# Second block's second product as seven half-size products, with its first weight streamed for each group

## The chip, the cores and the metric

One Trainium2 chip, all 8 cores, the same program on each with one of the eight sequences of 4096 tokens. The time is the device time of the slowest core in microseconds, the median of several runs.

## The reference, cut to what matters

Two blocks follow each other, each as x + layernorm(block(layernorm(x))). The first is a gated attention with a feed-forward part and is not touched. The second is

```python
W1 = _compose_weight(fc1_logits, fc1_A, fc1_B)   # 1024 x 4096
W2 = _compose_weight(fc2_logits, fc2_A, fc2_B)   # 4096 x 1024
h = jax.nn.gelu(jnp.einsum('bsd,df->bsf', x, W1))
return jnp.einsum('bsf,fd->bsd', h, W2)
```

where a composed weight is the sum of 32 selected low-rank products. The product h W2, with its 4096 terms, is the second product that the change is about.

## The kernel before, in words

A core works through stages: attention over 32 tiles of 128 tokens, in whose gaps W1 of the second block is composed and stored in DRAM as `w1c_d`; the first block's feed-forward part (lines L743 and L757); the composition of W2 in 64 steps of 16 matmuls (L780), each evacuated by ACT (L1299) into `w2c_b`; then the second block, in 8 groups of 4 tiles.

During the composition of W2, SP loads all of W1 into SBUF (`w1c_b`, 64 KB a partition, eight loads, L398) and the first two groups' normalized activations by transposed loads (`xnT`, two buffers, L402; later groups at L410).

A group of the second block first makes the up products: 32 blocks of 8 matmuls (L796), a block being 128 of the 4096 hidden features by 512 tokens. The block goes to one of four PSUM banks `fcb` (psC's halves, psD, psE), and TensorE waits before block j for the gelu of block j - 4 (semaphore `s_ge`). ACT applies the gelu and writes bf16 to `gT` (L1316). Then the down products: for each of 4 tiles 32 terms by 2 halves of the 1024 columns, 64 matmuls into psA or psB in turn (L816, and L806 for the last tile, which does one half after the other). For each tile DVE takes the moments from PSUM (L825, L826, L828, L842), POOL makes the inverse deviation (L438, L440), ACT normalizes into `yo` (L1306; L1323 for the last tile's halves), DVE adds the residual `x1r` into `fo` (L1125; L1141), SP stores it (L421; L418) and loads the residual two tiles on (L423). POOL issues nothing but its two small operations in this stage. The order on every engine is the order in which the program text lists the work, and semaphore counters hold it together.

TensorE's loops as they stand:

```python
for g in range(NG):
    e.wait_ge(s_xnT[g % 2], 16 * (g // 2 + 1))
    for fb in range(32):
        ...
        for c in range(8):
            mm = e.matmul(fcb[j % 4], w1c_b[:, o:o + 128], xnT[g % 2][:, c * 512:(c + 1) * 512], ...)
        mm.then_inc(s_f3, 1)
    for i in range(4):
        for fb in range(32):
            for n in range(2):
                mm = e.matmul(psAB[u % 2][:, n * 512:(n + 1) * 512], gT[...], w2c_b[...], ...)
        mm.then_inc(s_y, 1)
```

## Time and profile before

| what | us |
|---|---|
| median of 3 runs | 2405.53 |
| lowest, highest | 2405.48, 2406.17 |
| the profiled execution's own time | 2406.65 |
| its span on the slowest core (core 5) | 2405.1 |
| spans of the eight cores | 2393.9 to 2405.1 |
| granted TensorE clock of the cores | 0.990 to 0.992 |
| second block, first to last matmul | 1509.55 to 2394.50 |

The span runs from the first to the last instruction of a core. A matmul's recorded time (379 ns for a 128x512 one) overlaps its neighbours; the distance from one start to the next is the pace. PE is TensorE, DVE is VectorE, ACT is ScalarE, POOL is GpSimd, SP issues transfers; a q behind a name means the queue of that engine.

### The profile page before, as it was taken

The numbers are of one execution on the slowest core, as the hardware profiler recorded it, in microseconds if no ns is written. First come the engines' busy times: TensorE is split into PE (matmuls) and PEld (weight loads), VectorE is DVE, ScalarE is ACT, GpSimd is POOL, SyncE is SP. The second block draws the span as 40 slices with busy tenths as digits, with TensorE's granted clock in tenths as the row PEclk, the third lists the DMA queues.
The fourth block names the chain that finished last, engine by engine and source line by source line (L and its number), as shares of the span: only waits on it lengthen the run. The fifth ranks groups of instructions, "written<-read, shape, count | busy, mean of one in ns | idle before, by whom it ended". The sixth has DMA issues, their size and how long they took to land.

```text
span 2405.1 us, 31250 instructions; the slowest of 8 cores (2393.9 to 2405.1 us)
## 1 busy us (share of the span) xinstructions
PE 2302.3 (96%) x11028; PEld 1052.2 (44%) x11028; DVE 957.3 (40%) x1601; ACT 742.3 (31%) x1020; POOL 376.6 (16%) x462
## 2 busy tenths in 40 slices
PE   2699999999999999999999999999999999999998
PEld 1244444444444444444444444444444444444443
DVE  5576666654766876786763000010101010010101
ACT  4553444421432443343253111303121221213030
POOL 1222222201232232233233110000000000000000
PEclk9799999999999999999999999999999999999999
DMA  7559667668744344344358665021102111111101
GB/s 230 132 176 169 142 147 153 135 149 213 229 147 117 110 140 136 106 122 142 94 149 239 118 122 105 18 70 36 71 18 71 36 53 52 36 53 36 53 18 53
DMA packets 134121, 264.36 MB, mean 110 GB/s; under 512 B 74321, under 2 KB 74449, under 8 KB 130513
## 3 DMA queue, kind: packets, MB, share of 16 engines
q1 hardware_dynamic: 117074, 191.06, 25.9%
q0 software_dynamic: 12288, 62.92, 14.9%
q10 hardware_dynamic: 4608, 8.39, 0.9%
q8 instruction: 92, 1.51, 0.3%
q14 instruction: 59, 0.48, 0.1%
HBM read 224.59 MB, written 79.69 MB: 127 GB/s over the span
## 4 chain that ended last, share of the span: by engine, by line
PE 86%; DVE 4%; issue 3%; ACT 3%; DMA 2%; POOL 1%; DVEq 0%; SPq 0%; ACTq 0%; POOLq 0%
PE psC L796 9%; PE psA L816 9%; PE psB L816 9%; PE psD L656 7%; PE psC L743 6%; PE psB L757 6%; PE psA L757 6%; PE psD L796 5%; PE psE L796 5%; PE psC L780 4%; PE psB L569 3%; PE psA L569 3%; PE psD L743 3%; PE psE L743 3%; PE psE L780 2%
## 5 line engine op out<-in xcount | busy, mean ns | idle before, releaser
L825 DVE BATCH_NORM_STATS2 st<-psA 128x6 f32<-128x512 f32 x16 | 11.2, 699 | 774.5 <-PE psA L816 774.5
L796 PE MATMUL psC<-xnT,w1c_b 128*128 128x512 bf16 x1024 | 231.5, 379 | 1.2 <-ACT w2c_b L1299 1.2
L816 PE MATMUL psA<-w2c_b,gT 128*128 128x512 bf16 x1024 | 223.6, 379 | 0.0
L438 POOL TENSOR_TENSOR mva<-mva,powc 128x1 f32<-128x1 f32 x64 | 48.8, 763 | 1115.3 <-DVE mva L842 1103.1
L816 PE MATMUL psB<-w2c_b,gT 128*128 128x512 bf16 x960 | 209.6, 379 | 0.0
L656 PE MATMUL psD<-blk,resw 128*128 128x512 bf16 x864 | 198.2, 383 | 7.2 <-DMA blk<-b1t,idxu 4.0
L743 PE MATMUL psC<-h2T,w1a_b 128*128 128x512 bf16 x768 | 173.6, 379 | 1.7 <-ACT wst L1197 1.3
L757 PE MATMUL psA<-w2a_b,mT 128*128 128x512 bf16 x768 | 168.4, 379 | 0.0
L757 PE MATMUL psB<-w2a_b,mT 128*128 128x512 bf16 x768 | 168.4, 379 | 0.0
L796 PEld LDWEIGHTS psC<-xnT,w1c_b 128*128 128x128 bf16 x1024 | 100.2, 98 | 122.2 <-issue 1.7
L816 PEld LDWEIGHTS psA<-w2c_b,gT 128*128 128x128 bf16 x1024 | 100.0, 98 | 121.0
L1104 DVE SCALAR_TENSOR_TENSOR prel<-prel 128x512 f32<-128x512 f32 x192 | 136.6, 725 | 32.5 <-ACT prel L1276 32.5
L816 PEld LDWEIGHTS psB<-w2c_b,gT 128*128 128x128 bf16 x960 | 94.1, 98 | 113.1
L1316 ACT ACTIVATE gT<-psC 128x512 bf16<-128x512 f32 x128 | 76.3, 597 | 211.5 <-PE psC L796 211.5
L656 PEld LDWEIGHTS psD<-blk,resw 128*128 128x128 bf16 x864 | 84.2, 98 | 108.4 <-issue 12.7
L569 PE MATMUL psA<-wv_b,hT 128*128 128x512 bf16 x512 | 120.9, 391 | 5.2 <-ACT wv_b L1162 5.2
L796 PE MATMUL psE<-xnT,w1c_b 128*128 128x512 bf16 x512 | 121.0, 379 | 0.0
L796 PE MATMUL psD<-xnT,w1c_b 128*128 128x512 bf16 x512 | 121.0, 379 | 0.0
L569 PE MATMUL psB<-wo_b,hT 128*128 128x512 bf16 x512 | 117.6, 383 | 3.4 <-ACT wo_b L1162 3.4
L743 PEld LDWEIGHTS psC<-h2T,w1a_b 128*128 128x128 bf16 x768 | 74.2, 98 | 95.1 <-issue 7.5
L757 PEld LDWEIGHTS psB<-w2a_b,mT 128*128 128x128 bf16 x768 | 75.2, 98 | 90.6
L757 PEld LDWEIGHTS psA<-w2a_b,mT 128*128 128x128 bf16 x768 | 75.1, 98 | 90.7
(181 smaller groups left out, 2888.8 us busy)
## 6 DMA issues: line engine op xcount, KB each, us to landing
xs<-x SPq DMA_DIRECT2D x32, 512.0 KB, 11.0
xb_scr<-xs SPq DMA_DIRECT2D x32, 512.0 KB, 7.5
xa<-xb_scr SPq DMA_DIRECT2D x32, 512.0 KB, 4.2
xr<-xb_scr SPq DMA_DIRECT2D x32, 512.0 KB, 3.6
xo<-x SPq DMA_DIRECT2D x32, 512.0 KB, 4.4
x_scr<-yb SPq DMA_DIRECT2D x32, 512.0 KB, 5.2
x1r<-x_scr SPq DMA_DIRECT2D x32, 512.0 KB, 4.0
out<-fo SPq DMA_DIRECT2D x31, 512.0 KB, 2.9
```

Source lines behind the costliest of these rows:

```text
L438: e.tensor_tensor(m[:, 3:4], m[:, 2:3], powc[:, 0:1], op=ALU.pow).then_inc(*po.up())
L569: mm = e.matmul(ps[:, n * 512:(n + 1) * 512], hT[t % HT][:, c * 128:(c + 1) * 128], w[:, c * 1024 + n * 512:c * 1024 + (n + 1) * 512], sta ...
L656: mm = e.matmul(cbank(j), resw[:, (i // 4) * 8192 + q * 512 + (i % 4) * 128:(i // 4) * 8192 + q * 512 + (i % 4 + 1) * 128], blk[n % 2][:, ...
L743: mm = e.matmul(fcb[j % 4], w1a_b[:, c * HA + fb * 128:c * HA + (fb + 1) * 128], h2T[g % 2][:, c * 512:(c + 1) * 512], start=(c == 0), sto ...
L757: mm = e.matmul(psAB[u % 2][:, n * 512:(n + 1) * 512], mT[:, fb * 512 + i * 128:fb * 512 + (i + 1) * 128], w2a_b[:, fb * 1024 + n * 512:fb ...
L780: mm = e.matmul(fcb[j % 4], blk2[n % 2][:, q * 512 + (fb % 4) * 128:q * 512 + (fb % 4 + 1) * 128], resw2[:, h * 8192 + q * 512:h * 8192 + ...
L796: mm = e.matmul(fcb[j % 4], w1c_b[:, o:o + 128], xnT[g % 2][:, c * 512:(c + 1) * 512], start=(c == 0), stop=(c == 7))
L816: mm = e.matmul(psAB[u % 2][:, n * 512:(n + 1) * 512], gT[:, fb * 512 + i * 128:fb * 512 + (i + 1) * 128], w2c_b[:, fb * 1024 + n * 512:fb ...
L825: v.bn_stats(st[p][:, 0:6], src[:, 0:512]).then_inc(*dv.up())
L1104: v.scalar_tensor_tensor(pr, pr, 0.01, pr, op0=ALU.mult, op1=ALU.max).then_inc(s_lk, 1)
L1316: a.activation(gT[:, fb * 512:(fb + 1) * 512], fcb[i % 4], AF.Gelu_apprx_tanh).then_inc(s_ge, 1)
```

## The change

The first 24 of the 32 blocks of hidden features (3072 of 4096 terms) are split into two halves of 12 blocks, the output's columns into two halves of 512, and a group's tiles are taken in pairs (t, t + 2). With A the 2 by 2 arrangement of gelu blocks (tile by half of the terms) and B that of W2 (half of the terms by half of the columns), the four output quarters are made from seven products of 12 matmuls and not from eight, with sums and differences of the blocks of A and B as operands. The remaining 8 blocks are multiplied plainly and added in PSUM.

- B's four combinations (`wT1` to `wT4`) are made once, by 12 DVE operations over 2048 columns, during the composition of W2.
- A's combinations are made for each group by DVE (`sums`, 6 times 4 operations of 128x512 bf16), after every fourth gelu block; the up products' blocks come in the order `ORD`, so that matching blocks of the halves are ready together.
- A pair of tiles uses four PSUM banks: the group's first pair the banks of the up products (psC, psD, psE), the second pair psA and psB. TensorE makes four products into four banks, ACT copies three of them to SBUF (`copies`), TensorE makes three more with the plain terms behind them in the same banks, and last the plain terms of the fourth bank. DVE combines (`combine`, 8 additions of 128x512 f32) and takes the moments from SBUF.
- `w1c_b` is gone, for want of room. SP reads W1 from DRAM for every group, in 16 pieces of 512 KB (128 partitions by 8 runs of 512 bytes) through four buffers `w1r`, each piece serving two blocks. `xnT` has one buffer.
- The output stores and the residual loads move from SP to POOL. The last tile is no longer handled in halves.

The core of the diff (the index of a tile in the output, constants and empty lines are partly left out):

```diff
+PP = 12
+HALVES = [(m + 3 * b, h) for m in range(3) for h in range(2) for b in range(2)] + [(6, 0), (6, 1), (7, 0), (7, 1)]
+ORD = [4 * n + 2 * h + b for n, h in HALVES for b in range(2)]
...
-    w2c_b = arena("w2c_b", 32 * D, BF16, 48)
...
-    w1c_b = arena("w1c_b", 8 * FF, BF16, 136)
-    gT = arena("gT", 32 * 512, BF16, 0)
-    xnT = [arena(f"xnT{p}", 8 * 512, BF16, 32 + 8 * p) for p in range(2)]
-    x1r = [arena(f"x1r{p}", D, F32, 112 + 4 * p) for p in range(2)]
-    yo = [arena(f"yo{p}", D, F32, 120 + 4 * p) for p in range(2)]
-    fo = [arena(f"fo{p}", D, F32, 128 + 4 * p) for p in range(2)]
+    w2o = [arena(f"w2o{i}", PP * 512, BF16, o) for i, o in enumerate((50, 62, 74, 86, 98, 136, 148))]
+    wB11, wB21, wB22, wT1, wT4, wT2, wT3 = w2o
+    w2pa = arena("w2pa", 5 * D, BF16, 110)
+    w2pb = arena("w2pb", 3 * D, BF16, 160)
...
+    gA = arena("gA", 7 * PP * 256, BF16, 0)
+    gA4 = gA.rearrange("p (s q t) -> p s q t", s=7, q=PP)
+    gP = arena("gP", 8 * 512, BF16, 42)
+    xnT = arena("xnT", 8 * 512, BF16, 166)
+    w1r = [arena(f"w1r{p}", 2048, BF16, 174 + 4 * p) for p in range(4)]
+    y3a = [arena(f"y3a{p}", D, F32, 120 + 4 * p) for p in range(2)]
+    y3b = [arena(f"y3b{p}", D, F32, 128 + 4 * p) for p in range(2)]
+    x1r = [arena(f"x1r{p}", D, F32, 190 + 4 * p) for p in range(2)]
+    u2t = arena("u2t", 512, F32, 198)
...
-                e.dma_start(w1c_b[:, n * 4096:(n + 1) * 4096], w1c_d[:, n * 4096:(n + 1) * 4096]).then_inc(s_w1c, 16)
-            for g in range(2):
-                if g == 0:
-                    e.wait_ge(s_cm2, 56)
-                e.dma_start_transpose(xnT[g].rearrange("p (c t) -> p c t", c=8),
-                                      xn_d[g * 512:(g + 1) * 512, :]).then_inc(s_xnT[g], 16)
-            e.wait_ge(s_cm2, 64)
-            for u in range(2):
-                e.dma_start(x1r[u], x1_d[u * 128:(u + 1) * 128, :]).then_inc(s_x1r[u], 16)
+            def load_w1(c):
+                n, h = HALVES[c % 16]
+                if c >= 4:
+                    e.wait_ge(s_f3, 2 * c - 6)
+                e.dma_start(w1r[c % 4].rearrange("p (c f) -> p c f", c=8),
+                            w1c_d[:, n * 4096:(n + 1) * 4096].rearrange("p (c f) -> p c f", c=8)[:, :, h * 256:(h + 1) * 256]
+                            ).then_inc(s_stg[c % 4], 16)
+            def load_xnT(g):
+                e.wait_ge(s_f3, 32 * g)
+                e.dma_start_transpose(xnT.rearrange("p (c t) -> p c t", c=8),
+                                      xn_d[g * 512:(g + 1) * 512, :]).then_inc(s_xnT, 16)
+            e.dma_start_transpose(xnT.rearrange("p (c t) -> p c t", c=8), xn_d[0:512, :]).then_inc(s_xnT, 16)
+            for c in range(4):
+                load_w1(c)
             for g in range(NG):
-                if g + 2 < NG:
-                    e.wait_ge(s_f3, 32 * (g + 1))
-                    e.dma_start_transpose(xnT[g % 2].rearrange("p (c t) -> p c t", c=8),
-                                          xn_d[(g + 2) * 512:(g + 3) * 512, :]).then_inc(s_xnT[g % 2], 16)
-                for i in range(4):
-                    u = 4 * g + i
-                    if u == NT - 1:
-                        for n in range(2):
-                            h = slice(512 * n, 512 * n + 512)
-                            e.wait_ge(s_out, u + 1 + n)
-                            e.dma_start(out_d[u * 128:(u + 1) * 128, h], fo[1][:, h]).then_inc(s_os[1], 16)
-                        break
-                    e.wait_ge(s_out, u + 1)
-                    e.dma_start(out_d[u * 128:(u + 1) * 128, :], fo[u % 2]).then_inc(s_os[u % 2], 16)
-                    if u + 2 < NT:
-                        e.dma_start(x1r[u % 2], x1_d[(u + 2) * 128:(u + 3) * 128, :]).then_inc(s_x1r[u % 2], 16)
-            for p in range(2):
-                e.wait_ge(s_os[p], 16 * (16 + p))
+                for c in range(16 * g + 4, 16 * g + 20):
...
+            def tile_of(v):
+                return 4 * (v // 4) + v // 2 % 2 + 2 * (v % 2)
+            def load_x1r(v):
+                t = tile_of(v)
+                e.dma_start(x1r[v % 2], x1_d[t * 128:(t + 1) * 128, :]).then_inc(s_x1r[v % 2], 16)
+            for p in range(2):
+                e.wait_ge(s_x1s[p], 16 * 16)
+            for v in range(2):
+                load_x1r(v)
+            for q in range(2 * NG):
+                for v in (2 * q, 2 * q + 1):
+                    rstd1(mv2[v % 2], s_var5, v + 1, s_rs5)
+                for v in (2 * q, 2 * q + 1):
+                    t = tile_of(v)
+                    e.wait_ge(s_out, v + 1)
+                    e.dma_start(out_d[t * 128:(t + 1) * 128, :], (y3a, y3b)[v % 2][q % 2]).then_inc(s_os[v % 2], 16)
+                    if v + 2 < NT:
+                        load_x1r(v + 2)
+            for p in range(2):
+                e.wait_ge(s_os[p], 16 * 16)
         @block.tensor
...
+            def up3(g):
+                e.wait_ge(s_xnT, 16 * (g + 1))
+                for a in range(32):
+                    j = g * 32 + a
+                    c = j // 2
+                    if a % 2 == 0:
+                        e.wait_ge(s_stg[c % 4], 16 * (2 + c // 4 + 1))
+                    if j >= 4:
+                        e.wait_ge(s_ge, j - 3)
+                    if g >= 1 and a == 0:
+                        e.wait_ge(s_u, 8 * (2 * g - 1))
+                    for i in range(8):
+                        mm = e.matmul(fcb[j % 4], w1r[c % 4][:, i * 256 + a % 2 * 128:i * 256 + a % 2 * 128 + 128],
+                                      xnT[:, i * 512:(i + 1) * 512], start=(i == 0), stop=(i == 7))
+                    mm.then_inc(s_f3, 1)
+            def down3(g, t):
+                q = 2 * g + t
+                b1, b2, b3, b4 = pair_banks[t]
+                def product(ps, ga, w, last):
+                    for p in range(PP):
+                        mm = e.matmul(ps, gop(ga, p, t), w[:, p * 512:(p + 1) * 512], start=(p == 0),
+                                      stop=(last and p == PP - 1))
+                    return mm
+                def plain(ps, tile, n, first):
+                    for f in range(8):
+                        mm = e.matmul(ps, gP[:, f * 512 + tile * 128:f * 512 + (tile + 1) * 128],
+                                      w2p(2 * PP + f)[:, n * 512:(n + 1) * 512], start=(first and f == 0), stop=(f == 7))
+                    return mm
+                if t == 0:
+                    e.wait_ge(s_ge, 32 * g + 29)
+                elif g >= 1:
+                    e.wait_ge(s_u, 8 * (q - 1))
+                product(b1, 0, wB11, True).then_inc(s_y, 1)
+                e.wait_ge(s_tw, 12)
+                e.wait_ge(s_sc, 24 * (g + 1))
+                e.wait_ge(s_ge, 32 * (g + 1))
+                product(b3, 4, wT1, True).then_inc(s_y, 1)
+                product(b4, 1, wT3, True).then_inc(s_y, 1)
+                product(b2, 5, wT2, True).then_inc(s_y, 1)
+                e.wait_ge(s_pc, 3 * q + 1)
+                product(b1, 2, wB21, False)
+                plain(b1, t, 0, False).then_inc(s_y, 1)
+                e.wait_ge(s_pc, 3 * q + 2)
+                product(b3, 6, wB22, False)
+                plain(b3, t, 1, False).then_inc(s_y, 1)
+                e.wait_ge(s_pc, 3 * q + 3)
+                product(b4, 3, wT4, False)
+                plain(b4, t + 2, 0, False).then_inc(s_y, 1)
+                e.wait_ge(s_u, 8 * q + 1)
+                plain(b2, t + 2, 1, True).then_inc(s_y, 1)
...
+            for n in range(3):
+                h = slice(n * 2048, (n + 1) * 2048)
+                v.wait_ge(s_ce2, 8 * (n + 1))
+                v.tensor_tensor(wT1[:, h], wT3[:, h], wB11[:, h], op=ALU.subtract).then_inc(s_tw, 1)
+            for n in range(3):
+                h = slice(n * 2048, (n + 1) * 2048)
+                v.wait_ge(s_ce2, 8 * (n + 4))
+                v.wait_ge(s_tw, 3 + 3 * n)
+                v.tensor_tensor(wT2[:, h], wB22[:, h], wT1[:, h], op=ALU.subtract).then_inc(s_tw, 1)
+                v.tensor_tensor(wT3[:, h], wB22[:, h], wT3[:, h], op=ALU.subtract).then_inc(s_tw, 1)
+                v.wait_ge(s_tw, 3 + 3 * n + 1)
+                v.tensor_tensor(wT4[:, h], wB21[:, h], wT2[:, h], op=ALU.subtract).then_inc(s_tw, 1)
+            def sums(g, k):
+                a11, a21, a12, a22, s1, s2, s4 = (gA[:, (i * PP + 2 * k) * 256:(i * PP + 2 * k + 2) * 256] for i in range(7))
+                m = 24 * g + 4 * k
+                v.wait_ge(s_ge, 32 * g + 4 * k + 4)
+                v.tensor_tensor(s1, a21, a22, op=ALU.add).then_inc(s_sc, 1)
+                v.tensor_tensor(a21, a11, a21, op=ALU.subtract).then_inc(s_sc, 1)
+                v.wait_ge(s_sc, m + 1)
+                v.tensor_tensor(s2, s1, a11, op=ALU.subtract).then_inc(s_sc, 1)
+                v.wait_ge(s_sc, m + 3)
+                v.tensor_tensor(s4, a12, s2, op=ALU.subtract).then_inc(s_sc, 1)
+            def stats3(w, left, right):
+                v.bn_stats(st[w][:, 0:6], left).then_inc(*dv.up())
+                v.bn_stats(st[w][:, 6:12], right).then_inc(*dv.up())
+                v.wait_ge(*dv.now())
+                v.bn_aggr(mv2[w][:, 0:2], st[w]).then_inc(*dv.up())
+                v.wait_ge(*dv.now())
+                v.tensor_scalar(mv2[w][:, 2:3], mv2[w][:, 1:2], EPS, None, op0=ALU.add).then_inc(s_var5, 1)
+            def combine(q):
+                b1, b2, b3, b4 = pair_banks[q % 2]
+                ya, yc = y3a[q % 2], y3b[q % 2]
+                lo, hi = slice(0, 512), slice(512, 1024)
+                m = 8 * q
+                v.wait_ge(s_y, 8 * q + 4)
+                v.wait_ge(s_pc, 3 * q + 3)
+                v.tensor_tensor(u2t, b2, ya[:, lo], op=ALU.add).then_inc(s_u, 1)
+                v.wait_ge(s_u, m + 1)
+                v.tensor_tensor(ya[:, hi], ya[:, hi], u2t, op=ALU.add).then_inc(s_u, 1)
+                v.wait_ge(s_u, m + 2)
+                v.tensor_tensor(yc[:, hi], ya[:, hi], yc[:, lo], op=ALU.add).then_inc(s_u, 1)
+                v.tensor_tensor(yc[:, lo], yc[:, lo], u2t, op=ALU.add).then_inc(s_u, 1)
+                v.wait_ge(s_y, 8 * q + 5)
+                v.tensor_tensor(ya[:, lo], b1, ya[:, lo], op=ALU.add).then_inc(s_u, 1)
+                v.wait_ge(s_y, 8 * q + 6)
+                v.tensor_tensor(ya[:, hi], b3, ya[:, hi], op=ALU.add).then_inc(s_u, 1)
+                v.wait_ge(s_u, m + 6)
+                stats3(0, ya[:, lo], ya[:, hi])
+                v.wait_ge(s_y, 8 * q + 7)
+                v.tensor_tensor(yc[:, lo], b4, yc[:, lo], op=ALU.add).then_inc(s_u, 1)
+                v.wait_ge(s_yn5, 2 * q + 1)
+                v.wait_ge(s_x1r[0], 16 * (q + 1))
...
-                a.activation(yo[u % 2], psAB[u % 2], AF.Identity, bias=m[:, 4:5], scale=m[:, 3:4]).then_inc(s_yn5, 1)
+                if fb < PP:
+                    w = (wB11, wT3)[h][:, fb * 512:(fb + 1) * 512]
+                elif fb < 2 * PP:
+                    w = (wB21, wB22)[h][:, (fb - PP) * 512:(fb - PP + 1) * 512]
+                else:
+                    w = w2p(fb)[:, h * 512:(h + 1) * 512]
+                a.activation(w, fcb[j % 4], AF.Copy).then_inc(s_ce2, 1)
...
+            def copies(q):
+                b1, b2, b3, b4 = pair_banks[q % 2]
+                ya, yc = y3a[q % 2], y3b[q % 2]
+                if q >= 2:
+                    a.wait_ge(s_os[0], 16 * (q - 1))
+                a.wait_ge(s_y, 8 * q + 1)
+                a.activation(ya[:, 0:512], b1, AF.Copy).then_inc(s_pc, 1)
+                if q % 2 == 1:
+                    norm_b(q - 1)
+                a.wait_ge(s_y, 8 * q + 2)
+                a.activation(ya[:, 512:1024], b3, AF.Copy).then_inc(s_pc, 1)
+                if q >= 2:
+                    a.wait_ge(s_os[1], 16 * (q - 1))
+                a.wait_ge(s_y, 8 * q + 3)
+                a.activation(yc[:, 0:512], b4, AF.Copy).then_inc(s_pc, 1)
+            def norm_a(q):
+                m, ya = mv2[0], y3a[q % 2]
+                a.wait_ge(s_rs5, 2 * q + 1)
+                a.activation(ya, ya, AF.Identity, bias=m[:, 4:5], scale=m[:, 3:4]).then_inc(s_yn5, 1)
+            def norm_b(q):
+                m, yc = mv2[1], y3b[q % 2]
+                a.wait_ge(s_rs5, 2 * q + 2)
+                a.activation(yc, yc, AF.Identity, bias=m[:, 4:5], scale=m[:, 3:4]).then_inc(s_yn5, 1)
             for g in range(NG):
-                for fb in range(32):
-                    i = 32 * g + fb
-                    if fb == 2 and g >= 1:
-                        norm_out(4 * g - 1)
-                    a.wait_ge(s_f3, i + 1)
-                    if fb == 0 and g >= 1:
-                        a.wait_ge(s_y, 4 * g)
-                    a.activation(gT[:, fb * 512:(fb + 1) * 512], fcb[i % 4], AF.Gelu_apprx_tanh).then_inc(s_ge, 1)
-                for i in range(3):
-                    norm_out(4 * g + i)
-            a.wait_ge(s_rs5, NT)
```

## Rows read from the trace of the kernel before

**Rows 1.** The page: busy time of each engine, and TensorE's granted clock by slice.

```profile
PE 2302.3 (96%) x11028; PEld 1052.2 (44%) x11028; DVE 957.3 (40%) x1601; ACT 742.3 (31%) x1020; POOL 376.6 (16%) x462
...
PEclk9799999999999999999999999999999999999999
```

**Rows 2.** The page: chain that ended last, by engine and by line.

```profile
PE 86%; DVE 4%; issue 3%; ACT 3%; DMA 2%; POOL 1%; DVEq 0%; SPq 0%; ACTq 0%; POOLq 0%
PE psC L796 9%; PE psA L816 9%; PE psB L816 9%; PE psD L656 7%; PE psC L743 6%; PE psB L757 6%; PE psA L757 6%; PE psD L796 5%; PE psE L796 5%; PE psC L780 4%; PE psB L569 3%; PE psA L569 3%; PE psD L743 3%; PE psE L743 3%; PE psE L780 2%
```

**Rows 3.** Busy time by stretch, then granted clock, DMA share, GB/s.

```profile
1509.55:2394.50 884.95, 884.21 (x4096) 400.68 (x4096) 90.70 (x157) 190.59 (x288) 25.19 (x62) 1.00 0.14 45
1509.55:1564.96 55.41, 55.41 (x257) 25.14 (x258) 0.00 (x0) 19.68 (x32) 0.00 (x0) 1.00 0.05 19
1564.96:1620.22 55.26, 55.26 (x258) 25.05 (x256) 8.65 (x15) 4.21 (x4) 2.45 (x6) 1.00 0.26 77
...
1454.00:1475.00 21.00, 21.00 (x99) 9.55 (x98) 0.00 (x0) 3.58 (x6) 3.62 (x4) 1.00 0.76 151
```

**Rows 4.** The chain in order of time, second block: start us, us, what.

```profile
1564.96 13.81 PE psA L816 x64
...
1620.22 3.45 PE psC L796 x16
```

**Rows 5.** Instructions by line and form, 1450 to 2410 us: busy us, mean ns.

```profile
L1316 ACT ACTIVATE gT<-psC 128x512 bf16<-128x512 f32 x128 | 76.3, 597 | 211.5 <-PE psC L796 211.5
...
L1125 DVE TENSOR_TENSOR fo<-yo,x1r 128x1024 f32<-128x1024 f32 x31 | 38.0, 1225 | 90.2 <-ACT yo L1306 90.2
...
L1306 ACT ACTIVATE yo<-psA,mva 128x1024 f32<-128x1024 f32 x16 | 19.3, 1204 | 232.8 <-POOL mva L440 232.8
...
L825 DVE BATCH_NORM_STATS2 st<-psA 128x6 f32<-128x512 f32 x16 | 11.2, 699 | 774.5 <-PE psA L816 774.5
L826 DVE BATCH_NORM_STATS2 st<-psA 128x6 f32<-128x512 f32 x16 | 10.9, 680 | 0.0
...
L1141 DVE TENSOR_TENSOR fo<-yo,x1r 128x512 f32<-128x512 f32 x2 | 1.4, 692 | 2.2 <-ACT yo L1323 2.2
```

**Rows 6.** Timeline at a tile's end, moments to final addition: start us, us.

```profile
2269.62 0.70 DVE L825 BATCH_NORM_STATS2 st<-psA 128x6 f32<-128x512 f32 x1 [7.99 <-PE psA L816]
...
2274.21 1.23 DVE L1125 TENSOR_TENSOR fo<-yo,x1r 128x1024 f32<-128x1024 f32 x1 [2.72 <-ACT yo L1306]
```

**Rows 7.** The DMA view, issues by line: KB each, median us to landing.

```profile
x1r<-x_scr SPq DMA_DIRECT2D x32, 512.0 KB, 4.0
out<-fo SPq DMA_DIRECT2D x31, 512.0 KB, 2.9
...
w1b_scr<-w1a POOLq DMA_DIRECT2D x12, 512.0 KB, 8.1
...
out<-fo SPq DMA_DIRECT2D x2, 256.0 KB, 2.0
```

**Rows 8.** DMA view, 2272 to 2281 us: packets, MB, share of 16 engines.

```profile
q1 hardware_dynamic: 288, 1.05, 33.1%
```

**Rows 9.** The DMA view of 608 to 622 us.

```profile
q1 hardware_dynamic: 2632, 3.83, 91.0%
```

**Rows 10.** The DMA view of 1674 to 1684 us.

```profile
q1 hardware_dynamic: 4128, 1.05, 49.1%
```

**Rows 11.** Timeline of the kernel's end.

```profile
2393.87 0.70 DVE L1131 BATCH_NORM_STATS2 st<-psB 128x6 f32<-128x512 f32 x1 [6.21 <-PE psB L806]
...
2396.43 1.45 ACT L1323 ACTIVATE yo<-psB,mva 128x512 f32<-128x512 f32 x2 [11.95 <-POOL mva L440]
2397.30 1.36 DVE L1141 TENSOR_TENSOR fo<-yo,x1r 128x512 f32<-128x512 f32 x2 [2.16 <-ACT yo L1323]
...
2398.07 1.00 SPq L418 DMA_DIRECT2D out<-fo  x2
```

**Rows 12.** The DMA view of 1409 to 1424 us.

```profile
q0 software_dynamic: 362, 1.29, 43.7%
```

121 lines of the change are left out of this document (46 added, 75 removed).

## The prediction

> **What bounds the kernel now.** I read first the busy line and the granted clock of the page [rows 1]: TensorE is busy 96% of the span at a granted clock of nine tenths or more in every slice but one. Then the chain that ended last [rows 2]: 86% of it is TensorE, with the second block's lines L796 and L816 at the front. Then the busy time by stretch [rows 3]: from the first matmul of the second block at 1509.55 us to the last at 2394.50 us there are 4096 matmuls in 884.95 us, TensorE is busy for 884.21 of them, the clock is granted in full, DVE is busy 90.70, ACT 190.59, POOL 25.19, and the DMA engines 14%. The chain in order of time [rows 4] gives the pace without the modelled overlap: 64 matmuls in 13.81 us, 16 in 3.45 us, so 0.2158 us each, with no gap from one tile to the next. A group is 256 matmuls up, 55.25 us at that pace (55.41 in the first group, after its start), and 256 down, 55.26 us [rows 3]. This stage is TensorE's stream and nothing else, so a matmul taken out of it is worth 0.2158 us as long as nothing new makes TensorE wait.
>
> **What is removed.** Before, a pair of token tiles costs 2 tiles x 32 terms x 2 halves = 128 matmuls. After, 3072 of the 4096 terms go through 7 products of 12 matmuls (84) and the other 1024 through 4 x 8 = 32 plain ones, 116 together. Every one is still 128 by 512, bf16. 12 fewer for each of 16 pairs is 192, and 192 x 0.2158 = **41.4 us**. The pace should hold: in the stretch 1454 to 1475 us, with the DMA engines 76% busy, TensorE is busy 21.00 of 21.00 us [rows 3]. The up products keep their number and shape.
>
> **Work added to DVE.** For each group 24 additions of 128x512 bf16 (the sums of activations), and for each pair 8 of 128x512 f32 (the combination), plus the old moments and the final addition. The trace has no bf16-from-bf16 addition; the nearest is f32 128x512 at 0.692 us [rows 5]; nothing excludes half of that. I take the high end. Sums: 24 x 0.69 = 16.6 us in the 55.25 us of the up products. The last four can start when 24 of 32 blocks have passed the gelu, 8 x 1.73 = 13.8 us before the up products end, and take 4 x 0.8 = 3.2 us with their handovers. Combination: 8 x 0.69 + 2 x (0.70 + 0.68 + 0.4) + 2 x 1.23 = 11.5 us in the 25.0 us of a pair (116 x 0.2158). Hidden. The weight combinations, 12 operations of 128x2048, cost at most 12 x 2 x 1.225 = 29 us [rows 5]; DVE is empty in that stage (0.00 in 21 us, [rows 3]), and the last that they need is ready 16 blocks x 3.45 = 55 us before it ends, with another 55 us until the first product that uses them. Cost nothing.
>
> **Work added to ACT and the waits it brings.** Three copies of a bank for each pair, 0.597 us each by the gelu from PSUM of the same shape [rows 5]. Counted in matmuls from a pair's start: the first copy can start at 12 and is asked for at 48 (36 x 0.2158 = 7.8 us of cover), the second is asked for at 68, the third at 88, DVE's first addition (possible after 48) at 108. The one thing queued ahead is the previous pair's second normalization, which stands on ACT before the second copy in every odd pair: its DVE and POOL chain ends some 4.6 us after the pair's end (from the first moments at 2269.62 to the final addition at 2274.21 us, [rows 6]), plus 0.8 for the added addition and 0.6 because DVE is still busy, so at about 6.0 us; the copy is asked for at 68 x 0.2158 = 14.7 us. Cover 8 us. At the start of the first product the gelu of the last block is still open, but only the second product asks for it, 2.6 us later, and it takes 0.6. At the next group's up products the banks were read a pair ago, and the first gelu waits for the last down product as before. Nothing for these.
>
> **The queues.** SP loses its eight 1 MB loads during composition, the out and the x1r transfers; it gets only weight loads and the transposed loads. The single xnT buffer is refilled at the start of the down products, 50 us ahead of its use. POOL now issues out and x1r behind its two small operations of the pair; the next moments come over 15 us later, and a pair has 25 us for four issues. x1r is wanted some 18 us after its issue; its landing was 4.0 us when SP issued it [rows 7]. No cost.
>
> **The streamed weight** is the one cost of another kind. Each group reads the composed weight anew: 16 pieces of 512 KB, in runs of 512 bytes, 1024 packets each. A piece feeds 16 matmuls, 3.45 us, and four buffers let a load start 3 pieces, 10.4 us, ahead of need. No packet of 512 bytes is in the trace, so I bound it. Low: 4 KB rows, 288 packets at 33.1% of 16 engines over 9 us [rows 8] are 165 ns for 3.65 KB, that is 23 ns for 512 bytes, 64 packets an engine, 1.5 us a piece. High: a packet costs what one costs where mostly 2 KB and 256 byte ones are mixed, 91.0% x 16 x 14 us / 2632 = 77 ns [rows 9], 4.95 us a piece. Between: the transposed load's 4128 packets of 256 bytes, 49.1% x 16 x 10 us / 4128 = 19.0 ns [rows 10]; two of them for 512 bytes is 38 ns and 2.4 us. I take 2.4, as the row nearest in packet size. It is under 3.45, and with 2.0 us to land (the 256 KB store [rows 7]) under the 10.4 ahead. Cost nothing, DMA busy 70% in the up stretch. The Trainium skill ("DMA: Bandwidth & Descriptors", Specifications) puts the least transfer for full rate at 512 bytes; by that a piece would cost the byte price of the low end, and the sum would be the same.
>
> **The end.** Before, the last tile's first half had its moments early, normalization and addition went by halves, and SP stored two 256 KB pieces [rows 11]. After the last matmul there is now: DVE still busy from the pair's first tile, since its chain starts 28 matmuls (6.0 us) before the end and takes 0.8 + 4.6 + 1.2 = 6.6 us, so +0.6; an addition, +0.8; both halves' moments, +0.6; a whole normalization and addition, 1.20 + 0.24 + 1.23 = 2.67 against 2.23 from 2396.43 to 2398.66, +0.4; a 512 KB store for one of 256 KB, 2.9 - 2.0 = +0.9 [rows 7]; issued by POOL, +0.4 as an estimate. Together **+3.7 us**. The store from POOL is bounded by 2.9 and 8.1 us (its 512 KB conversions, which were in a crowd [rows 7]); I take the near one, since the end is quiet; with 8.1 the end costs 8.9.
>
> **Sum**, against the profiled execution's own 2406.65 us (span 2405.1): 2406.65 - 41.4 + 3.7 = 2368.9. The median of the runs, 2405.53, is 1.1 lower, so I predict **2368 us**. A difference of 0.2% (4.8 us) is about what can be told from no change.
>
> **Rivals.** (1) *Waits inside the pairs.* If the handovers among ACT, DVE and POOL ran out of cover, a pair would lose perhaps 1 us: 16 us, 2384. For it: seven ordered waits a pair. Against: covers of 8 us and more. (2) *Bursts ahead of the weight stream.* As a group's up products begin, the previous pair's two stores and two loads of 512 KB are issued by POOL. In software-issued traffic a packet took 43.7% x 16 x 15 us / 362 = 290 ns [rows 12]; 4 x 8 packets an engine are 9.3 us if the stream's small packets must take turns with them, against 10.4 - 2.4 - 2.0 = 6.0 us of slack, so 3.3 us late, at seven group starts: 24 us, 2392, and up to 2402 if landing is slower too. Against it: at 165 ns a packet the burst is 5.3 us, inside the slack. The Trainium skill (same page, "Queues, rings and completion order") says that each engine takes turns between queues by the packet; this is the rule that would bring the delay, and no row here shows a small-packet stream beside such a burst. (3) *The stream is slower than its use*, the one on the other side. Piece 15 of a group must land at 30 blocks, 51.8 us; its load ends at 3.45 + 12 L + 2.0, so it decides from L = 3.9 us a piece. At 4.95 it lands at 64.9, 13.1 us late in each of 8 groups, 105 us: 2473. For it: twice the mean price of 38 ns is enough, and all eight cores read at once, 152 GB/s each. Against it: the transposed loads, on all eight cores too, with half the packet, went at 19 ns.
>
> **Chances.** The forecast 0.70, waits in the pairs 0.07, bursts 0.12, slow stream 0.11. The forecast's own spread runs from 2362 (no cost at the end, and a little) to 2373 (the store at 8.1); to 2390 the range takes in the first rival and half of the second, about 0.8 in all. All but the third are faster by over 0.2%, save a sliver where bursts meet a slow landing, or where L is just past 3.9: faster 0.86, same 0.03, slower 0.11.
>
> **What would show it.** Per pair of tiles 25.0 us on TensorE instead of 27.6, per group 105.3 instead of 110.5, the whole stage near 843.5 us; no wait of TensorE on a weight piece; pieces landing 4 to 5 us after issue; DMA 60 to 80% busy in the up stretch; the way from the last matmul's end to the last issue about 3 us longer. A TensorE gap every second block late in the up products says the third rival; gaps only in the first ten blocks of a group, the second; gaps before the second use of a bank, the first. A span of the stage over 870 us makes the prediction wrong, as does a matmul pace other than 0.216 us.

## The result, and the profile after

The changed kernel takes 2374.29 us (median of five executions) against 2405.83 for the kernel before in the same series. Both kernels now and then have an execution in which one die runs slower; without these the two medians are 2373.3 and 2405.7, and all ratios, intervals and times below leave them out. The ratio is 0.9865, 95% interval 0.9848 to 0.9882, or 32.4 us less. The prediction said 2368, within 2362 to 2390.

The changed kernel's busy time by stretch, on its slowest core (core 4), as in [rows 3]: the stretch and its length, then us and instructions of TensorE's matmuls, its weight loads, DVE, ACT and POOL, then granted clock, DMA share and GB/s. The lines are for the whole second block and for its first up products, down products and second up products:

```profile
1509.75:2352.60 842.85, 842.77 (x3904) 381.90 (x3904) 245.51 (x474) 219.42 (x336) 58.18 (x122) 1.00 0.45 124
1509.75:1565.16 55.41, 55.41 (x257) 25.14 (x258) 9.18 (x24) 19.68 (x32) 0.00 (x0) 1.00 0.53 142
1565.16:1615.23 50.07, 50.07 (x233) 22.70 (x232) 18.13 (x30) 7.79 (x10) 4.66 (x10) 1.00 0.29 75
1615.23:1670.49 55.26, 55.26 (x258) 25.05 (x256) 13.17 (x31) 19.63 (x32) 3.02 (x6) 1.00 0.62 180
```

Against [rows 3]: 3904 matmuls for 4096, and 842.85 us with 842.77 of them busy. From the first matmul's start to the last one's end it is 842.77 us, where before it was 884.22 (1509.55 to 2393.77; the 2394.50 given above for the last matmul's end is 0.7 us past it): **41.45 us less, 192 x 0.2158 = 41.43**. The other cores show the same: 842.77 to 843.33 us on all eight, for 884.21 to 884.22 before. The down products of a group take 50.07 us, 232 x 0.2158. DVE is up from 90.70 to 245.51 us, POOL from 25.19 to 58.18, the DMA engines from 14% to 45%, and next to none of it is on TensorE's way: on the slowest core TensorE's one wait in the stage is the 1.2 us for ACT that was there before, and the longest stage, 843.33 us on core 2, has one wait of 0.4 us for a piece of the weight. The chain in order of time shows the products without a gap, 12 matmuls in 2.59 us, and the group's last ones followed at once by the next group's up products:

```profile
1565.16 2.59 PE psC L847 x12
1567.75 2.59 PE psD L847 x12
...
1609.19 2.59 PE psB L847 x12
1615.23 3.45 PE psC L836 x16
```

The new operations' prices in the changed kernel (columns as in [rows 5]):

```profile
L1205 DVE TENSOR_TENSOR gA<-gA 128x512 bf16<-128x512 bf16 x48 | 20.4, 425 | 5.0
...
L1238 DVE TENSOR_TENSOR y3a<-y3a,x1r 128x1024 f32<-128x1024 f32 x16 | 19.6, 1225 | 6.0 <-ACT y3a L1436 6.0
...
L584 POOL DMA_DIRECT2D x1r<-x_scr x30 | 16.2, 541 | 0.4 <-issue 0.4
```

The weight stream on the changed kernel's page, in the lines of the queues and the issues, over the whole program:

```profile
DMA packets 265951, 323.12 MB, mean 136 GB/s; under 512 B 76225, under 2 KB 207425, under 8 KB 263361
...
w1r<-w1c_scr SPq DMA_DIRECT2D x128, 512.0 KB, 4.4
```

The DMA view of its first group's up products (packets, MB, share of the window's 16 engines):

```profile
q1 hardware_dynamic: 15468, 7.80, 52.5%
```

And the DMA view of a later group's start (1721 to 1734 us), first the queues as above, then the issues with their median us to landing. The software queue is POOL's, the hardware queue SP's:

```profile
q0 software_dynamic: 358, 1.34, 31.3%
q1 hardware_dynamic: 1989, 1.00, 30.1%
...
w1r<-w1c_scr SPq DMA_DIRECT2D x3, 512.0 KB, 7.8
x1r<-x_scr POOLq DMA_DIRECT2D x2, 512.0 KB, 8.0
out<-y3a POOLq DMA_DIRECT2D x1, 512.0 KB, 5.1
out<-y3b POOLq DMA_DIRECT2D x1, 512.0 KB, 7.1
```

A bf16 addition of 512 columns is 425 ns, not the 692 that I took as the high end. The stream's packets took 52.5% x 16 x 55.41 us / 15468 = 30.1 ns each, 1.9 us a piece: between the byte price (23) and my 38. So packets of 512 bytes did not go at the byte price of the long rows either; they took 1.3 times as long. A piece lands 4.4 us after its issue, but 7.8 us beside POOL's stores and loads at a group's start, where 10.4 is the limit. A packet of POOL's took 31.3% x 16 x 13 us / 358 = 182 ns there.

What is left of the difference is at the end. Timeline of the changed kernel's last microseconds, beside [rows 11]:

```profile
2351.71 0.81 PE L853 MATMUL psA<-w2pb,gP 128*128 128x512 bf16 x3
2352.52 1.23 DVE L1238 TENSOR_TENSOR y3a<-y3a,x1r 128x1024 f32<-128x1024 f32 x1 [0.93 <-ACT y3a L1436]
2353.66 0.68 DVE L1240 TENSOR_TENSOR y3b<-psA,y3b 128x512 f32<-128x512 f32 x1
...
2357.17 0.26 POOL L457 TENSOR_SCALAR mva<-mva 128x1 f32<-128x1 f32 x1 [0.17 <-POOL mva L455]
...
2358.94 1.23 DVE L1245 TENSOR_TENSOR y3b<-y3b,x1r 128x1024 f32<-128x1024 f32 x1 [2.64 <-ACT y3b L1441]
2360.74 0.54 POOL L596 DMA_DIRECT2D out<-y3b  x1 [2.45 <-DMA out<-y3a]
```

The closing drains of the changed kernel, by source line. A drain is the last thing in each engine's queue; the columns are count, duration in ns (three times), first and last start:

```profile
L297 POOLq EVENT_SEMAPHORE  x2: 17/17/17, 2372.8 to 2372.8; - x2
L297 SPq DRAIN  x1: 129/129/129, 2289.1 to 2289.1; - x1
...
L297 POOLq DRAIN  x1: 9056/9056/9056, 2363.7 to 2363.7; - x1
```

The same of the kernel before:

```profile
L273 POOLq EVENT_SEMAPHORE  x2: 17/17/17, 2404.9 to 2405.0; - x2
...
L273 POOLq DRAIN  x1: 8902/8902/8902, 2396.0 to 2396.0; - x1
...
L273 SPq DRAIN  x1: 7/7/7, 2400.8 to 2400.8; - x1
```

The last matmul ends at 2352.52 us. POOL issues the last store at 2360.74, waits for it to land, and only then starts its drain, at 2363.7, which takes 9.06 us; the other engines are released at 2372.8. In the kernel before, POOL had nothing to do after its two small operations of the last tile. Its drain began at 2396.0, 2.2 us after the last matmul, and its 8.90 us ran beside normalization, addition and store; it, and not the store that SP had seen land at 2400.8, ended the kernel. So the way from the last matmul's end to the end of the span is 20.4 us for 11.3: +9.1, where the prediction had +3.7. It is 11.3 to 11.4 us on all eight cores before and 20.4 to 20.5 after. 41.45 - 9.05 = 32.4, less 0.2 by which the stage starts later on the core shown, is the gain of the two profiled spans, 32.2 (2405.1 to 2372.9), and agrees with the measured 32.4.

### The profile page after: what moved, and what is told of

Its sections match the earlier page's. It is cut to its first block, busy times and chain, and to the rows that moved or that the text cites. A ratio compares the mean times of both kernels' runs of the same rounds, so it can differ in the third digit from the quotient of the medians.

```text
span 2372.9 us, 31723 instructions; the slowest of 8 cores (2363.5 to 2372.9 us)
## 1 busy us (share of the span) xinstructions
PE 2261.0 (95%) x10836; PEld 1033.5 (44%) x10836; DVE 1129.1 (48%) x1932; ACT 770.8 (32%) x1067; POOL 414.6 (17%) x526
## 4 chain that ended last, share of the span: by engine, by line
PE 85%; DVE 4%; issue 3%; DMA 3%; ACT 2%; POOL 1%; DVEq 0%; SPq 0%; ACTq 0%; POOLq 0%
PE psC L836 9%; PE psD L694 7%; PE psC L781 6%; PE psB L795 6%; PE psA L795 6%; PE psD L836 5%; PE psE L836 5%; PE psC L818 4%; PE psB L607 3%; PE psB L847 3%; PE psD L781 3%; PE psE L781 3%; PE psA L607 3%; PE psA L847 3%; PE psC L847 3%
## 5 line engine op out<-in xcount | busy, mean ns | idle before, releaser
L836 PE MATMUL psC<-xnT,w1r 128*128 128x512 bf16 x1024 | 231.5, 379 | 1.2 <-ACT w2pb L1415 1.2
L836 PEld LDWEIGHTS psC<-xnT,w1r 128*128 128x128 bf16 x1024 | 100.1, 98 | 122.2 <-issue 1.6
L1200 DVE TENSOR_TENSOR gA<-gA 128x512 bf16<-128x512 bf16 x48 | 20.3, 424 | 266.8 <-ACT gA L1454 266.8
L836 PE MATMUL psD<-xnT,w1r 128*128 128x512 bf16 x512 | 121.0, 379 | 0.0
L836 PE MATMUL psE<-xnT,w1r 128*128 128x512 bf16 x512 | 120.9, 379 | 0.0
L818 PE MATMUL psC<-resw,blkb 128*128 128x512 bf16 x512 | 114.7, 383 | 2.4 <-ACT w2o L1415 2.4
L1391 ACT ACTIVATE mT<-prel 128x512 bf16<-128x512 f32 x96 | 60.4, 629 | 148.3 <-DVE prel L1169 148.3
L449 POOL TENSOR_TENSOR mv<-mv,powc 128x2 f32<-128x2 f32 x32 | 48.3, 1510 | 313.3 <-DVE mv L902 313.3
L781 PE MATMUL psD<-h2T,w1a_b 128*128 128x512 bf16 x384 | 90.7, 379 | 5.4 <-ACT prel L1386 5.4
L1436 ACT ACTIVATE y3a<-y3a,mva 128x1024 f32<-128x1024 f32 x16 | 19.9, 1242 | 233.0 <-POOL mva L457 233.0
```

Source lines behind the costliest of these rows:

```text
L449: e.tensor_tensor(m[:, 4:6], m[:, 2:4], powc, op=ALU.pow).then_inc(*po.up())
L781: mm = e.matmul(fcb[j % 4], w1a_b[:, c * HA + fb * 128:c * HA + (fb + 1) * 128], h2T[g % 2][:, c * 512:(c + 1) * 512], start=(c == 0), sto ...
L818: mm = e.matmul(fcb[j % 4], blk2[n % 2][:, q * 512 + (fb % 4) * 128:q * 512 + (fb % 4 + 1) * 128], resw2[:, h * 8192 + q * 512:h * 8192 + ...
L836: mm = e.matmul(fcb[j % 4], w1r[c % 4][:, i * 256 + a % 2 * 128:i * 256 + a % 2 * 128 + 128], xnT[:, i * 512:(i + 1) * 512], start=(i == 0 ...
L1200: v.tensor_tensor(s1, a21, a22, op=ALU.add).then_inc(s_sc, 1)
L1391: a.activation(mT[:, (fb - 1) * 512:fb * 512], prel[(i - 1) % 4], AF.Square).then_inc(s_sqa, 1)
```

## The experiments

Three questions: is POOL's drain what ends the kernel; was everything but the removed matmuls free; and how near was the weight stream to being late. On the first, the theory: the drain starts when POOL is free, about 9 us long whatever went before. Rival: the last store itself, issued by POOL, is the longer one, as the prediction priced it.

**Last pair's stores on SP.** In the changed kernel:

```diff
 (SP, after the last load)
+            for v in (NT - 2, NT - 1):
+                t = 4 * (v // 4) + v // 2 % 2 + 2 * (v % 2)
+                e.wait_ge(s_out, v + 1)
+                e.dma_start(out_d[t * 128:(t + 1) * 128, :], (y3a, y3b)[v % 2][1]).then_inc(s_stg[4 + v % 2], 16)
 (POOL)
-                for v in (2 * q, 2 * q + 1):
+                for v in (2 * q, 2 * q + 1) if q < 2 * NG - 1 else ():
```

> The changed kernel with the last pair's two stores issued by SP and not by POOL. Theory: what is long at the end is POOL's closing drain, 9.06 us, which starts only when POOL has seen its last store land (2363.7 us in the changed kernel's profile). POOL would be free at 2357.4 us, after its last small operation, so the drain ends near 2366.5 and the kernel is 6.3 us shorter: about 2368 us for a changed kernel of 2374.3. Rival (the extra end lies in the store itself, its issue by POOL and its landing, as the prediction had it): at most 0.5 us shorter.

Measured: 2365.2 us, ratio to before 0.984 (0.9825 to 0.9854). By the two ratios, 0.9865 and 0.984, that is 6.0 us less than the changed kernel; from the last matmul's end to the end of the span it is 14.1 us for 20.4, the 6.3 of the theory. The drain starts at 2353.6, with POOL's last small operation, and ends three microseconds after SP has seen the store land (closing drains of this run):

```profile
L297 POOLq DRAIN  x1: 9107/9107/9107, 2353.6 to 2353.6; - x1
...
L297 SPq DRAIN  x1: 7/7/7, 2359.6 to 2359.6; - x1
```

**The opposite, in the kernel before.**

```diff
 (SP)
-                            e.wait_ge(s_out, u + 1 + n)
-                            e.dma_start(out_d[u * 128:(u + 1) * 128, h], fo[1][:, h]).then_inc(s_os[1], 16)
 (POOL, after the last tile's two operations)
+                e.wait_ge(s_out, NT + n)
+                e.dma_start(out_d[(NT - 1) * 128:NT * 128, h], fo[1][:, h]).then_inc(s_oz[1], 16)
+            e.wait_ge(s_oz[1], 32)
```

> The kernel before with the last tile's two half stores issued and awaited by POOL and not by SP, nothing else. Theory: POOL's drain starts near 2401.7 us and not at 2396.0, so 5.6 us slower than before. Rival (only issue and landing matter): 0.5 us slower.

Measured: 2410.9 against 2404.4, ratio 1.0029 (1.0018 to 1.0041), 7 us slower. The rival's 0.5 us (1.0002) is outside the interval, and so is anything under 4.3 us. From the last matmul's end to the end of the span it is 17.1 us for 11.3, so +5.8 for the theory's 5.6. POOL's drain is 8.73 us long and starts at 2400.6 us of a span of 2409.6:

```profile
L274 POOLq DRAIN  x1: 8729/8729/8729, 2400.6 to 2400.6; - x1
```

**POOL out of the last tile, in the kernel before.** Here the square root in the last tile's inverse deviation is left out, and DVE makes the rest.

```diff
-            v.tensor_scalar(mv2[1][:, 2:3], mv2[1][:, 1:2], EPS, None, op0=ALU.add).then_inc(s_var5, 1)
+            v.tensor_scalar(mv2[1][:, 2:3], mv2[1][:, 1:2], EPS, None, op0=ALU.add).then_inc(*dv.up())
+            v.wait_ge(*dv.now())
+            v.reciprocal(mv2[1][:, 3:4], mv2[1][:, 2:3]).then_inc(*dv.up())
+            v.wait_ge(*dv.now())
+            v.tensor_scalar(mv2[1][:, 4:5], mv2[1][:, 3:4], mv2[1][:, 0:1], -1.0, op0=ALU.mult, op1=ALU.mult).then_inc(s_rs5, 1)
 (POOL)
-            for u in range(NT):
+            for u in range(NT - 1):
```

> The kernel before with POOL left out of the last tile: DVE scales the last tile by the inverse of its variance and not of its deviation (the inverse square root is left out for this tile), so that POOL ends with the tile before. Theory: POOL's drain is then over near 2392 us and the end is set by the store's landing at 2400.8: 4 us faster than before. Rival (the drain follows the last transfer whoever issued it, or its length fills up to the same end): within 0.7 us of before, the chain being shorter by some 0.5 us.

Measured: 2400.8, ratio 0.9983 (0.9974 to 0.9992), 4 us faster. From the last matmul's end to the end of the span it is 6.7 us for 11.3. The drain lies between 2382.4 and 2391.3 us and SP, after its store, is the last (closing drains of this run):

```profile
L273 POOLq DRAIN  x1: 8901/8901/8901, 2382.4 to 2382.4; - x1
...
L273 SPq DRAIN  x1: 7/7/7, 2399.9 to 2399.9; - x1
```

Three kernels, three positions of the drain, and the end moves with it or, when it is early enough, no more. Counted from the last matmul's end the drain starts at 2.2 us before, at 8.1 in the second of these runs, 11.2 in the changed kernel and 4.7 in the first run, and the span ends at 11.3, 17.1, 20.4 and 14.1, each time 9.0 to 9.4 us later. The rival is out; that the drain ended the kernel before too had gone unseen in the prediction. Why the drain takes 9 us was not looked into.

**The stream and POOL's transfers alone.** The kernel before with the stream through four buffers, output stores and residual loads behind POOL, and the old down products. The sums, the copies, the additions and the single buffer of `xnT` are not in it, though the expectation calls it all of the change but the seven products:

```diff
-                e.dma_start(w1c_b[:, n * 4096:(n + 1) * 4096], w1c_d[:, n * 4096:(n + 1) * 4096]).then_inc(s_w1c, 16)
+                e.dma_start(w1r[c % 4].rearrange("p (c f) -> p c f", c=8), ...).then_inc(s_stg[c % 4], 16)
...
-                        mm = e.matmul(fcb[j % 4], w1c_b[:, o:o + 128], xnT[g % 2][:, c * 512:(c + 1) * 512],
+                        mm = e.matmul(fcb[j % 4], w1r[w % 4][:, o:o + 128], xnT[g % 2][:, c * 512:(c + 1) * 512],
```

> The kernel before with all of the change but the seven products: the first weight streamed in 128 pieces through four buffers, output stores and residual loads issued by POOL, the down products as they were. Theory (the stream is hidden, the removed matmuls are the whole gain, the end costs POOL's late drain): the stretch from the first to the last matmul of the second block stays at 884.95 us and the kernel is 6.7 us slower than before, as with the last stores alone on POOL (1.0029 of it). Rival (the stream or the transfers behind POOL cost something that the gain of the products covers): the stretch longer by more than 1 us.

Measured: 2410.7 against 2404.2, ratio 1.0025 (1.0014 to 1.0036): 6 us slower, as the last stores alone. From the first matmul to the first operation that waits for the last one it is 1507.66 to 2391.98 us, 884.32, and in the kernel before 1509.55 to 2393.87 [rows 11], 884.32 as well. The only wait of TensorE in the stage is the one for ACT that was there before.

```profile
1507.66 3.61 PE L810 MATMUL psC<-xnT,w1r 128*128 128x512 bf16 x16 [1.16 <-ACT w2c_b L1313]
...
2391.98 0.70 DVE L1145 BATCH_NORM_STATS2 st<-psB 128x6 f32<-128x512 f32 x1 [6.21 <-PE psB L820]
```

So the streamed weight, 64 MB in packets of 512 bytes, costs nothing at four buffers. That the sums, copies and additions cost TensorE nothing either is shown by the changed kernel's own trace, whose stage is shorter by the 192 matmuls and no less.

**Runs of 256 bytes.** Each piece in two transfers of half the columns:

```diff
-                            w1c_d[...].rearrange("p (c f) -> p c f", c=8)[:, :, h * 256:(h + 1) * 256]
+                for b in range(2):
+                    f = h * 256 + b * 128
+                                w1c_d[...].rearrange("p (c f) -> p c f", c=8)[:, :, f:f + 128]
```

> The changed kernel with each piece of the streamed weight read in two transfers with runs of 256 bytes: twice the packets, the same bytes. In the changed kernel a packet of 512 bytes took 30.1 ns of an engine, 1.9 us a piece. Theory A (small packets cost like the transposed loads' 256 byte ones, 19.0 ns): 2.4 us a piece, DMA 66% busy in the up stretch, time unchanged within 1 us. Theory B (a fixed price for each packet, 30 ns at either size): 3.85 us a piece, at the 3.9 from which the stream was said to be late: DMA over 95% busy, and 0 to 40 us slower, with TensorE gaps late in a group's up products.

Measured: 2372.8, ratio 0.9868 (0.985 to 0.9885), the changed kernel's own. Its stream in the DMA view of the first group's up products:

```profile
q1 hardware_dynamic: 34206, 8.63, 68.8%
```

68.8% x 16 x 55.41 us / 34206 packets = 17.8 ns for 256 bytes (the window holds a little over two thousand packets a piece), against 30.1 for 512. As theory A had it, the queue keeps up: the stage is longer by 2.4 us on one core (core 6, with two waits for pieces, 1.7 us) and by at most 0.5 on the others. The limit is nearer, not reached.

**Fewer buffers.** In the changed kernel `c % 4` becomes `c % 2` or `c % 3`, and the load waits for two or three pieces back:

```diff
-                if c >= 4:
-                    e.wait_ge(s_f3, 2 * c - 6)
+                if c >= 2:
+                    e.wait_ge(s_f3, 2 * c - 2)
```

> The changed kernel with two buffers for the streamed weight and not four: a load starts one piece (3.45 us) ahead of need, not three (10.4). A piece lands 4.1 to 4.4 us after its issue, plus 0.3 for the handovers. If latency and not rate is what the buffers cover: a piece every 4.7 us, 1.25 us lost on 14 of 16 pieces in each of 8 groups, 140 us slower than the changed kernel, near 2510 us. If a load's 4.4 us were mostly rate (so that four buffers were close to late too): gaps of the same size, but landing above 5 us and DMA over 80% busy in the up stretch.

> The changed kernel with three buffers: a load starts 6.9 us ahead. Theory: enough for 4.4 us everywhere but at a group's start, where the pieces land 7.8 us after issue beside POOL's four transfers: 1 to 2 us lost at 7 group starts, 7 to 14 us slower than the changed kernel. That would show the second rival of the prediction at work, inside the four buffers' slack. If the bursts delay nothing on the way: unchanged.

Measured: two buffers 2459.4 us, ratio 1.0229 (1.0196 to 1.0261), by the ratios 87 us slower than the changed kernel and not 140. TensorE's waits with two buffers, on the slowest core (us in total, times, longest):

```profile
PE psD L836 <- DMA w1r<-w1c_scr: 38.4, 36, 2.9
...
PE psC L836 <- DMA w1r<-w1c_scr: 23.6, 31, 2.1
```

Direction and mechanism are as expected, the size is not: a piece lands in 3.9 us here (median), not 4.4, and with the handover one comes every 4.2 us and not 4.7. Over 112 pieces the 0.75 us each are 84. The median landing stays under 5 us and the DMA engines are 47% busy in the up stretch (1515 to 1570 us), so that it is latency and not rate. The stage on the slowest core is 932.4 us for 842.8, 89.6 more, and some of that is not lateness but clock: in five spells, every one just behind a wait of 2.1 to 2.7 us for a piece, the granted clock is 1.2 and not 2.4 GHz, and together they cost some 8.5 us. The expectation had no term for it.

Three buffers: 2388.5 us, ratio 0.9942 (0.9925 to 0.9959), by the ratios 18 us slower than the changed kernel, past the 7 to 14. TensorE's waits with three buffers, on the slowest core:

```profile
PE psC L836 <- DMA w1r<-w1c_scr: 10.7, 6, 3.0
...
PE psD L836 <- DMA w1r<-w1c_scr: 1.2, 3, 0.4
```

They lie at the groups' starts, as TensorE's timeline of the same run shows on core 0, which is the slowest:

```profile
1626.56 1.89 PE L836 MATMUL psE<-xnT,w1r 128*128 128x512 bf16 x8
1631.17 1.02 PE L836 MATMUL psC<-xnT,w1r 128*128 128x512 bf16 x4 [2.72 <-DMA w1r<-w1c_scr]
```

Its stage is 860.8 us, 18.0 more than with four buffers. Of these 11.9 are the waits listed; another 3.4 come from the clock: behind a wait of 2.50 us at 1739.15 us, sixteen matmuls took 5.30 us, not 3.61, at a granted clock of 1.2 GHz for most of the time, and a second such spell follows a wait of 2.99 us that ended at 2063.6 us. No kernel with four buffers has such a spell in the stage.

**Three buffers, half the burst.** The residual loads after the first two bring 128 of 1024 columns; the rest of the residual is left unloaded.

```diff
-                e.dma_start(x1r[v % 2], x1_d[t * 128:(t + 1) * 128, :]).then_inc(s_x1r[v % 2], 16)
+                c = slice(0, D if v < 2 else 128)
+                e.dma_start(x1r[v % 2][:, c], x1_d[t * 128:(t + 1) * 128, c]).then_inc(s_x1r[v % 2], 16)
```

> The three-buffer kernel a5 with the residual loads after the first two cut to 128 of 1024 columns (the rest of the residual stays that of the first tiles, so most of the last addition's input is left unloaded). In a5 TensorE waited 2.3 to 2.9 us for a piece at group starts, beside two stores and two loads of 512 KB. Theory (burst beside the stream): with half of the burst gone the pieces land within 6.9 us and the waits fall below 0.5 us a group: 2375 to 2378 us, for a5's 2390. Rival (three buffers are late from the handovers, the issue behind the group's transposed load, or HBM): as slow as a5 within 3 us.

Measured: 2372.4, ratio 0.9867 (0.985 to 0.9885): all 18 us are gone, and on the slowest core TensorE has no wait for a piece. The DMA view of 1615 to 1632 us, with the whole burst (three buffers, as above):

```profile
w1r<-w1c_scr SPq DMA_DIRECT2D x4, 512.0 KB, 8.1
```

The same view with half the burst:

```profile
w1r<-w1c_scr SPq DMA_DIRECT2D x5, 512.0 KB, 4.5
```

So the second rival's mechanism is real: it takes a piece from 4.5 to 8.1 us, and the four buffers' 10.4 us hide it. Whether turns between the queues or plain shared bandwidth does it was not told apart.

**A version that beats both.** First the last tile by halves:

```diff
+                v.bn_stats(st[1][:, 0:6], yc[:, lo]).then_inc(*dv.up())
+                v.wait_ge(s_y, 8 * q + 8)
+                v.tensor_tensor(yc[:, hi], b2, yc[:, hi], op=ALU.add).then_inc(s_u, 1)
...
+                v.tensor_scalar(s[:, 2:3], s[:, 1:2], EPS, None, op0=ALU.add).then_inc(s_var5, 1)
+                v.wait_ge(s_yn5, 2 * q + 1)
+                v.wait_ge(s_x1r[0], 16 * (q + 1))
+                v.tensor_tensor(ya, ya, x1r[0], op=ALU.add).then_inc(s_out, 1)
```

> The run above and the last tile handled by halves: its left half's moments before the last product is done, the first tile's residual addition after the last tile's moments, normalization, addition and store by halves. Theory: POOL's last operation comes 1.2 us earlier (0.6 from the moments, 0.6 from DVE not being busy), and with it the drain and the end: about 2367 us. Rival (the store chain sets the end): 1.2 + 0.4 + 0.9 = 2.5 us shorter than the run above.

Measured: 2365.8, ratio 0.9841 (0.9828 to 0.9854); no difference in time can be told from the run with the last pair's stores on SP. From the last matmul's end to the end of the span it is 13.4 us for 14.1, so 0.7 of the 1.2 expected. The moments do come earlier, but POOL's power operation takes 1.50 us beside the moved addition (timeline):

```profile
2352.00 1.22 DVE L1237 TENSOR_TENSOR y3a<-y3a,x1r 128x1024 f32<-128x1024 f32 x1
2352.13 1.50 POOL L463 TENSOR_TENSOR mva<-mva,powc 128x1 f32<-128x1 f32 x1 [4.19 <-DVE mva L1234]
```

**The same, with the addition after POOL.** One line more, `v.wait_ge(s_rs5, NT)`, ahead of the addition.

> The run a2 with one wait more: DVE adds the first tile's residual only once POOL has finished its two operations for the last tile. In a2 POOL's power operation took 1.50 us beside that addition and 0.55 us everywhere else. Theory (an addition with both inputs in SBUF holds POOL up): 0.55 us again, POOL free 0.9 us earlier, its drain and the end 0.9 us earlier than in a2, about 2365.4 us. Rival (the 1.50 us is the profiler's rough POOL span): unchanged.

Its timeline at the same place:

```profile
2353.83 0.55 POOL L463 TENSOR_TENSOR mva<-mva,powc 128x1 f32<-128x1 f32 x1 [4.19 <-DVE mva L1234]
...
2355.06 1.23 DVE L1238 TENSOR_TENSOR y3a<-y3a,x1r 128x1024 f32<-128x1024 f32 x1 [1.38 <-POOL mva L465]
```

The operation is back at 0.55 us on every core (1.50 on every core in the run before, a2), and what depends on it moves too: from the last matmul's end to the end of the span it is 12.5 us for 13.4. So the hold-up is real and costs 0.9 us. The times alone do not tell: 2365.5 us, three executions, a ratio of 0.9832 (0.9811 to 0.9853), covers both the 0.9 us and nothing.

**The last root off POOL.**

```diff
+                    if g == NG - 1 and t == 1:
+                        a.activation(mv3[0][:, 5:6], cst[:, C_ONE:C_ONE + 1], AF.Sqrt)
...
+            a.wait_ge(s_var5, NT)
+            a.activation(mv2[1][:, 5:6], mv2[1][:, 2:3], AF.Sqrt).then_inc(s_tw, 1)
```

> The run a2 with the last tile's inverse deviation made by ACT (square root, its table loaded ahead while the last products run) and DVE (reciprocal), so that POOL ends with the tile before the last. Theory: POOL's 9.1 us drain then ends some 10 us after the second-to-last tile's moments, just under the store's landing, and the end is set by SP's store: 2.5 to 3.5 us faster than a2, near 2363 us. Rival (a table load falls into the chain, 1.3 us or twice that): 0 to 2 us faster than a2.

Measured: 2359.7, ratio 0.9815 (0.9799 to 0.983): 45 us faster than the kernel before, some 12 faster than the changed one by the ratios, 6 faster than a2, more than the 2.5 to 3.5 expected. From the last matmul's end to the end of the span it is 8.5 us in the profile (2349.6 to 2358.1), against 13.4 in a2's (2349.8 to 2363.2), so 4.9 of the 6 are at the end; the rest is within the two intervals. In a2 SP had seen its store land at 2358.7 us and the drain ran on to 2363.0: these 4.3 us alone are more than the expectation gave for the whole step. The drain ends at 2356.6, before SP's store is in (closing drains of this run):

```profile
L297 POOLq DRAIN  x1: 9107/9107/9107, 2347.5 to 2347.5; - x1
...
L297 SPq DRAIN  x1: 7/7/7, 2357.9 to 2357.9; - x1
```

## Why the prediction was right, point by point

- *The gain of 41.4 us from 192 matmuls*: 41.45 in the stage; pace 0.2158 kept with the DMA engines at 53 and 62% in the up products. b2 shows that the stream and POOL's transfers give and take nothing before the last matmul.
- *DVE, ACT and the waits inside the pairs at nothing*: right. DVE at 245.5 of 842.9 us is under a third busy, TensorE has no wait in the stage but the old one of 1.2 us, and no gap before a bank's second use, so the first rival is out. The sums were priced too high (0.69 for 0.42 us), without effect.
- *The stream at nothing*: right, with a packet at 30.1 ns inside the bounds of 23 and 77, where 38 was taken; the DMA engines were 53 and 62% busy in the first two groups' up products, not the 70% of the estimate. A packet of half the size took 17.8 ns (a3), near the transposed loads' 19.0 [rows 10]. The third rival needed 60 ns (3.9 us a piece).
- *The bursts, second rival*: its mechanism is there (a7 against a5), its price was not: the pieces land at 7.8 us, and the limit is 10.4. The rival took 290 ns for each of POOL's packets; they took 182. 32 of them are 5.8 us, inside the 6.0 of slack.
- *The end at +3.7 us*: this is the step that missed. It measured +9.1. The way from the last matmul to the last issue, which the step had added up to some 2.8 us, was +3.5 (8.76 for 5.30 us). Of this POOL's issue has 0.7, for a term of +0.4 that stood on no row: from the last addition's end to the issue's end it is 1.1 us for 0.4. The rest of the miss is POOL's drain of 9 us, which was in the trace of before, hidden behind the store, and which a store awaited by POOL pushes out by its whole way. The step took the store's landing for the end of the kernel before; it landed at 2400.8 us, and the drain ran on to 2404.9. The price given for the store by POOL (+0.4, its landing bounded at 8.1) was of the right place and the wrong mechanism: POOL's last store landed in 2.9 us. The forecast 2368 came out 5 to 6 us low for this.
- *The range*: here was some luck. Had only the forecast held, the spread was 2362 to 2373, and the time lies just past it. It is inside the stated range because that was widened to 2390 for two rivals, neither of which cost the slowest core anything.

## What to carry to other kernels

Where TensorE's stream has no gap, a removed matmul is worth its pace and nothing else has to be argued; the work goes into showing that the replacement's copies, additions and transfers have cover. Before an engine is given the last transfer of a program, look at the closing drain of each engine's queue: on POOL it is 9 us, and it should begin as early as possible, so the last tile's work and store belong to others. A ring of buffers is to be sized by the landing time beside the largest burst, not by the median: four buffers hide 7.8 us, three do not. A stream that comes late can cost clock on top of the wait.
